# Loads of the skewed near tiles issued by ScalarE's queue, one step later

**Trace summary.** How to read it: one execution, slowest core, us unless ns; L and a number is a source line. 1 busy time by engine, 2 the same in 40 slices (tenths; PEclk the granted TensorE clock), 3 DMA queues, 4 the chain that set the end, 5 groups by cost and what they waited for, 6 DMA issues and landing times.

```text
span 470.8 us, 14478 instructions; the slowest of 8 cores (463.6 to 470.8 us)
## 1 busy us (share of the span) xinstructions
PE 406.4 (86%) x5470; PEld 324.7 (69%) x5470; DVE 370.8 (79%) x893; ACT 306.7 (65%) x740; POOL 229.7 (49%) x249
## 2 busy tenths in 40 slices
PE   0998598767888889999899998999989989988983
PEld 0548594535667768888788786888878867766772
DVE  7998288887878777878887879787888777888783
ACT  1373263556677657777777677777777757777881
POOL 7100003534446636657576666665756653644321
PEclk9995599985999979999999999999999979999998
DMA  8578995645676964878777887688777573576322
GB/s 187 213 201 261 295 292 142 237 136 168 165 215 181 249 204 142 254 219 234 224 233 224 263 222 237 186 241 257 235 231 214 154 214 96 169 222 215 110 78 99
DMA packets 103474, 95.56 MB, mean 203 GB/s; under 512 B 6840, under 2 KB 90041, under 8 KB 102624
## 3 DMA queue, kind: packets, MB, share of 16 engines
q1 hardware_dynamic: 101388, 90.23, 65.2%
q0 software_dynamic: 768, 2.10, 1.6%
q10 hardware_dynamic: 1248, 2.31, 1.3%
HBM read 51.29 MB, written 43.32 MB: 201 GB/s over the span
## 4 chain that ended last, share of the span: by engine, by line
PE 37%; DVE 35%; DMA 9%; ACT 7%; issue 6%; DVEq 3%; SPq 1%; POOLq 0%; ACTq 0%; POOL 0%
DVE lg L1607 10%; DVE least L1600 7%; PE po L737 7%; PE lg L688 5%; PE pk L803 4%; PE pk L814 4%; DVE tlin L1290 3%; DVE mparts L1577 3%; DVE mrest L1579 3%; PE aux L768 2%; DVE fold L1317 2%; PE tpy L714 2%; DMA prow<-prob 2%; DMA opnd_x<-kxlo 2%; PE tpx L698 2%
## 5 line engine op out<-in xcount | busy, mean ns | idle before, releaser
L1216 POOL TENSOR_TENSOR bandu<-fold,consts 128x256 f32<-128x256 f32 x128 | 104.3, 818 | 127.0 <-DVE nmax L1607 124.0
L1607 DVE CUSTOM_DVE_ANT_0 lg<-lg,bandu,least 128x512 f32<-128x512 f32 x128 | 97.1, 759 | 26.6 <-DVE least L1600 18.7
L1153 ACT ACTIVATE prob<-lg,nmax 128x256 f32<-128x256 f32 x128 | 61.5, 480 | 62.7 <-DVE nmax L1607 61.0
L1142 ACT ACTIVATE probT<-tpx 128x512 f32<-128x512 f32 x128 | 77.0, 601 | 25.9 <-PE tpx L698 25.0
L1600 DVE TENSOR_REDUCE least<-lg 128x1 f32<-128x512 f32 x128 | 87.4, 683 | 0.0
L737 PE MATMUL po<-probT,vals 128*18 128x128 f32 x2048 | 70.6, 280 | 1.8 <-POOL nearA L1261 1.8
L1290 DVE SCALAR_TENSOR_TENSOR tlin<-consts,aux 128x128 f32<-128x128 f32 x113 | 39.0, 349 | 33.1 <-PE aux L653 33.0
L737 PEld LDWEIGHTS po<-probT,vals 128*18 128x18 f32 x2048 | 51.6, 99 | 17.6 <-issue 14.5
L688 PE MATMUL lg<-keys,qa_even 96*128 96x128 bf16 (+7 forms) x232 | 51.5, 300 | 7.5 <-DVE least L1600 5.3
L688 PE MATMUL lg<-keys,qa_odd 96*128 96x128 bf16 (+7 forms) x232 | 49.8, 288 | 4.9 <-ACT prob L1153 2.9
L714 PE MATMUL tpy<-consts,prob 128*128 128x128 f32 x256 | 52.1, 287 | 0.4 <-ACT probT L1147 0.2
(11 more groups left out here) (229 smaller groups left out, 828.2 us busy)
## 6 DMA issues: line engine op xcount, KB each, us to landing
skew<-tlin SPq DMA_DIRECT2D x32, 512.0 KB, 4.9
prow<-prob SPq DMA_DIRECT2D x96, 128.0 KB, 3.5
fq<-skew SPq DMA_DIRECT2D x16, 512.0 KB, 5.5
near<-prow SPq DMA_DIRECT2D x64, 128.0 KB
wi<-in_wi SPq DMA_DIRECT2D x16, 512.0 KB, 6.2
xn<-in_wo SPq DMA_DIRECT2D x16, 512.0 KB, 6.5
keys_x<-opnd_x SPq DMA_DIRECT2D x12, 288.0 KB, 6.7
keys<-opnd_k SPq DMA_DIRECT2D x24, 136.0 KB, 4.3
```

The source lines that it names most:

```text
L1142: a.activation(places(NT // 2, NT), tpx[:], ACT.Exp, scale=-1.0).then_inc(tpx_read, 1)
L1153: a.activation(prob[:, n % NR], bank(near_bank(n))[:, 0:WIN], ACT.Exp, bias=nmax[:, n % NM:n % NM + 1], scale=-1.0).then_inc(prob_ready, 1)
L1216: p.tensor_tensor(bandu[:, n % NF, 0:WIN].rearrange("p (a c) -> p a c", a=2), fold[:, hd, t].rearrange("p (a c) -> p a c", a=1).to_broadca ...
L1607: v.tensor_tensor_reduce(yb, yb, bandu[:, n % NF], 1.0, found, ALU.add, ALU.min, accum_out=nmax[:, n % NM:n % NM + 1]).then_inc(max_ready, 1)
```

**Old kernel.**

| what | value |
|---|---|
| median of 3 runs | 474.7 us (473.24 to 475.77) |
| the profiled execution, its own time | 472.57 us |
| its span on the slowest core | 470.8 us (cores: 463.6 to 470.8) |
| busy: PE, DVE, ACT, POOL | 406.4, 370.8, 306.7, 229.7 us |
| chain that ended last: PE, DVE, DMA, ACT, issue | 37%, 35%, 9%, 7%, 6% |
| exponentials into `prob`, first and last start | 77.5 and 449.3 us, 128 of them, about 2.93 us apart |
| stores `prow<-prob` of 128 KB, issue to landing | 3.5 us median |

**Task.**

```
xn = layernorm(x)                                   # x: 8 x 1024 x 256
q, k, v = proj(Wq), proj(Wk), proj(Wv)              # 16 heads of 16
logits = (q k' + q a_k' + k a_q' + a_q a_k') / 4    # a_* = E*[clip(l - m, -64, 64) + 64]
attn = softmax(logits)
y = x + attn v + attn a_v + moe(xn)                 # top 2 of 8 experts, capacity 128, gelu
```

**Change tried.** The load of each pair of skewed tiles leaves SyncE's step k + 3 and stands in ScalarE's step k + 4, behind that step's exponential. Its two waits, its addresses and its semaphore stay the same.

```diff
@@ SyncE, step(n)
-                    k = n - LW - 1
-                    if k % 2 == 0 and 0 <= k < STEPS:
-
-                        ge(sp, near_done, k // QD - 1)
-                        sp.wait_ge(win_out[k // 2 % (NR // 2)], 32 * (k // NR + 1))
-                        src = bass.AP(prow.tensor, (k % NP) * P * WIN, [[WIN + 1, P], [P * WIN, 2], [1, P]])
-                        sp.dma_start(near[:, k % NP:k % NP + 2, :], src).then_inc(near_in[k // QD % 2], 16)
@@ ScalarE, step n
                         a.activation(prob[:, n % NR], bank(near_bank(n))[:, 0:WIN], ACT.Exp,
                                      bias=nmax[:, n % NM:n % NM + 1], scale=-1.0).then_inc(prob_ready, 1)
+                    k = n - LW - 2
+                    if k % 2 == 0 and 0 <= k < STEPS:
+
+                        ge(act, near_done, k // QD - 1)
+                        act.wait_ge(win_out[k // 2 % (NR // 2)], 32 * (k // NR + 1))
+                        src = bass.AP(prow.tensor, (k % NP) * P * WIN, [[WIN + 1, P], [P * WIN, 2], [1, P]])
+                        a.dma_start(near[:, k % NP:k % NP + 2, :], src).then_inc(near_in[k // QD % 2], 16)
```

**Forecast.** The prediction took the kernel to be bound by TensorE and VectorE handing work to each other. It summed 474.7 us, plus 1 for issues, minus 0.2 at the end, to about 475.3, and forecast 475.2 us, range 470.5 to 479.5.

**After the run.** Change in run time: +0.8%.

Over six runs each, beside one another, the changed kernel takes 477.85 us in the median (475.17 to 479.58) and the kernel before 474.27 us (473.24 to 475.77). The ratio is 1.008, with a 95% interval of 1.0052 to 1.0108: slower by 3.6 us. The profiled execution took 475.17 us. In a few executions of any of these kernels one die is granted a lower clock and the time is over 20 us longer (499.2 us once for the kernel before); the ratios leave these out.

What follows compares the result with a forecast made beforehand.

Steps and rivals of the forecast that it cites:

- The near loads are not on the path: In the steady steps, near loads are off the chain: PE waited for one once in the whole run, for 0.2 us.
- a freed SyncE buys nothing: SyncE's waits for stores, 117.6 us, go and stores are issued earlier; by itself no gain, since no engine waited for them.
- 64 issues on ScalarE: Each follows an exponential of 0.48 us that hides most of it; 0 to 0.1 us each, in all 0 to 3, likeliest 1.
- The new wait for the pair's stores: On ScalarE, three steps, 8.8 us, after the pair's last exponential; issues and landing need about 4.5 us, so it rarely binds.
- the sum: Whole kernel: 474.7 us plus 1 for the issues minus 0.2 for the end, about 475.3 us.
- The end: Last near load, issued at 457.62 us: PE's matmuls ahead of its use ended at 460.48, so loading earlier saves some 0.2 us.
- The other side: SyncE brings transfers forward, the drain after the last step shortens by 4 us: 471 us; chance 0.2 for faster by over 0.5%.
- The most likely case: Whole kernel's time within 0.5% of the kernel before, chance 0.5; slower by over 0.5% had 0.3.

**Why the prediction was right in its range and missed the main cause.**

The main cause: in steps 112 to 120 a burst of 1,024 KB loads makes DRAM stores and skewed loads land late, and the change lets this reach the two engines that set the pace. ScalarE, whose order every step of the attention passes through, now waits for a pair's stores to land (9.8 us after their issue on the slowest profiled core, which held ScalarE for 2.5 us, and up to 3.1 us on others). TensorE (PE in the profile) waits for the skewed tiles, whose loads now go out later, for up to 2.2 us. These eight steps took 18.37 to 18.39 us on every core before and up to 21.33 us after. With the two loads of the experts' rows cut from 1,024 to 128 KB they took 18.55 to 18.95 us, and the changed kernel took 1.0025 of the kernel before (1.0003 to 1.0046) in place of 1.008. So this stage holds some two thirds of the 3.6 us. This is an estimate, as the two ratios come from two chips and their intervals are wide. How it divides between the two waits was not measured: with ScalarE's wait alone the stage took up to 20.78 us, while on the core with 21.33 us the longer wait was TensorE's.

- **The near loads are not on the path, and a freed SyncE buys nothing.** Right. Moving the loads one step later on SyncE's queue took its blocking wait from 117.6 to 15.1 us in total and left the time at 1.000 (0.9981 to 1.002).
- **64 issues on ScalarE are mostly hidden and cost 0 to 3 us, likeliest 1.** Right in size, as far as the runs tell. An issue of 0.37 us delays ScalarE's next instruction by 0.17 us, and this reaches the step time only at some steps. From step 36 on those steps add up to 1.1 us on the least delayed cores (0.15, 0.13, 0.13 and 0.12 in steps 40 to 92, then three times 0.18), and on five of eight cores another 0.3 in steps 100 to 104. With the two loads cut, 1.2 us were left. No run measured the issues alone, since the one meant to do so, with 64 small transfers issued by ScalarE, slowed all the transfers.
- **The new wait for the pair's stores has 8.8 us, the stores need 4.5, so it should rarely bind.** This is the step that failed: the sum got no term for the wait. It does bind rarely, once in the trace of the slowest core, but then ScalarE stood for 2.5 us. With the loads left to SyncE and the wait alone added to ScalarE, the kernel took 2.2 us more than before (ratio 1.0047), 0.56 us of it in steps where the changed kernel loses nothing. Both sides of the comparison were averages of the run. The longest landing of a store in the trace before was 7.3 us, and 8.6 us on core 1, where the prediction set 3.5. The steps of this stage are shorter than 2.93 us: a ScalarE that nothing holds issues the load 6.9 to 7.9 us after the start of the pair's last exponential, and not 8.8 us after it. The second store is issued about 1 us after that start, so a landing of 7.3 us does not fit.
- **What the sum lacked on TensorE's side.** The loads come later and land late in the same burst, so TensorE waits too: 2.2 us on the core with the longest stage, 0.2 us at most on any core before. On the slowest core it waited 0.2 us in this stage, and 0.9 and 0.5 us in two earlier steps, 17 and 81, far from the burst. Moved yet another step back on ScalarE, they cost TensorE up to 6.3 us on a core and the kernel 1.7%.
- **The end: about 0.2 us for an earlier last load.** Too small to be told apart. From the last exponential to the end of the span it is 21.3 us on core 7 both before and after.
- **The other side: 471 us, by a shorter drain after the last step.** It did not come: that drain is unchanged, although the last stores are no longer held behind a load.

The measured 477.85 us lies inside the range of 470.5 to 479.5, but that is luck as far as the mechanism goes: the only cost that the forecast of 475.2 named above itself was issues of up to 3 us, and it was the waits that filled the room. The most likely case there was no change within 0.5%, and the kernel was slower by 0.8%.

The Trainium skill bears on this on the page "DMA: Bandwidth & Descriptors". Its section "Issuing engines are not separate DMA queues" says that transfers issued by different engines share the same 16 DMA engines and interleave, and that issuing from several engines saves only the sequencer's issue time. The trace agrees: the skewed load on ScalarE's queue took 6.9 us behind large loads issued by SyncE, where the median was 4.0 to 4.5 us on the cores that show it.

The section "Two DMAs through the same engine are not ordered" asks that the issuing engine wait for the first transfer's semaphore before it issues one that reads its data. This is the wait that moves with the issue, and here it cost up to 2.2 us by itself.

**What to carry to other kernels.**

A transfer that depends on another one takes its wait along to whichever engine issues it, so ask what else stands behind that wait in the engine's order, and leave such chains on an engine with nothing to compute. Weigh a wait on a landing by the latest landing of its stage, where large loads are issued near it, by the step time of that stage and by the slowest core, not by medians of the run. The starts of one instruction per step, compared between two kernels, show at once whether a loss is spread over all steps or sits in one stage.

**What was not expected of the hardware.**

- 64 transfers of 1 KB in rows of 8 bytes, DRAM to DRAM, issued by ScalarE beside the loads on SyncE, none of which any step waited for, brought the kernel from 472.22 to 527.4 us (516.81 in the fastest of four runs), while the packets and bytes of SyncE's queue stayed the same. Which part of it does the harm, the short rows, the writes to DRAM or that all 64 read the same rows, stays open.
- With the experts' loads cut, a wait of 2.1 us on ScalarE cost 0.1 us, as the step of 3.06 us behind it shrank to 1.37 us and the next of 2.67 to 2.18. One of 2.5 us in the changed kernel left its steps 112 to 120 1.4 us longer than on the least delayed core, 0.4 of it in a step in which TensorE waited for a skewed tile.
